# Attention on one NeuronCore: a turn's pairs moved to two partition halves, with 64x64 blocks on four quarters of TensorE

## The diff under test

`attention` is written anew on `turns`: one step now handles a turn `t`, two pairs at once. The two pairs of a turn stand side by side in the free dimension before the transposition (`xn[:, c]` is 128 tokens x (2 pairs x 64)), and after it on two partition halves, one pair each. All products are 64x64 blocks: the row half of the array is the pair (or the sequence), and the column half is chosen so that the four blocks of a group lie on the four quarters. `turn_probs` is a `matmul` against a 64x64 identity in place of a `transpose`. There is one buffer instead of two for most tiles, and one set of PSUM banks.

Biases no longer come by a row of ones: `bq` and `bk` are added in `copy_q` (ScalarE) and `copy_k` (VectorE), `bv` in `add_v`, and `bo` is added once to all of `H` by GpSimd (`add_bias`). The subtraction of the maximum moves into the exponent's `bias`, so that ScalarE reads the scores from PSUM, in one instruction per chunk. The mask is found from `v`'s two extra columns (`find_mask`) and multiplied on the output rows (`add_out`). Weights are loaded to both partition halves (15 loads for three), and the memsets of `prep` go, but for two small ones. Attention's semaphores are cleared after its barrier and given to the recurrence; `turn_norm` is given existing semaphores instead of new ones, and `rw` and `moe` get theirs ahead.

```diff
-    bank = lambda k, b: ps[:, 4 * k + b, :]
-    NPREP = 12
+    QB, KB, VB, SB, XB, HB, OB = 0, 1, 2, 4, 7, 4, 2
+    NPREP = 2
...
+    def add_bias(pool):
+        pool.wait_ge(s.loaded, 16 * s.n_loaded)
+        pool.wait_ge(m.ln.dve, 3)
+        h3 = H[:].rearrange("p (n d) -> p n d", d=D)
+        nc.gpsimd.tensor_tensor(h3, h3, bo[:].unsqueeze(1).broadcast_to([P, NP * NC, D]), ALU.add).then_inc(s.biased, 1)
...
+    def turn_x(pe, t):
+        pe.wait_ge(s.xn, t + 1)
+        if t:
+            pe.wait_ge(s.probs, 2 * t)
         for c in range(NC):
-            mm = pe.transpose(bank(k, 3)[0:D + 1, P * c:P * (c + 1)], xn[k][:, c, :], ident[:])
+            mm = pe.transpose(ps[:, XB, P * c:P * (c + 1)], xn[:, c].rearrange("p k d -> p (k d)"), ident[:])
         mm.then_inc(s.turned, 1)
...
+    def project_qk(pe, t):
+        pe.wait_ge(s.xt, t + 1)
+        if t:
+            pe.wait_ge(s.pt0, t)
         for j in range(2):
-            pe.matmul(bank(k, 1 + j)[0:D, 0:NC * P], wqk[:, D * j:D * (j + 1)], x, start=True, stop=True)
+            for r in HALVES:
+                mm = pe.matmul(ps[r, QB + j, 0:NC * P], wqk[r, D * j:D * (j + 1)], xt[r].rearrange("p c n -> p (c n)"), start=True, stop=True)
+        mm.then_inc(s.proj, 1)
+
+    def copy_q(act, t):
+        act.wait_ge(s.proj, t + 1)
+        nc.scalar.activation(qT[:].rearrange("p c n -> p (c n)"), ps[:, QB, 0:NC * P], ACT.Identity, bias=bqk[:, 0:1]).then_inc(s.q, 1)
+
+    def copy_k(dve, t):
+        dve.wait_ge(s.proj, t + 1)
+        nc.vector.tensor_scalar(kT[:].rearrange("p c n -> p (c n)"), ps[:, KB, 0:NC * P], bqk[:, 1:2], None, ALU.add).then_inc(s.k, 1)
+
+    def project_v(pe, t):
+        pe.wait_ge(s.xt, t + 1)
+        if t:
+            pe.wait_ge(s.free, t)
+        w = D + 3
         for c in range(NC):
-            mm = pe.matmul(bank(k, 3)[:, (D + 2) * c:(D + 2) * (c + 1)], xt[k][:, c, :], wv[:], start=True, stop=True)
-        mm.then_inc(s.proj, 1)
+            for b, h in enumerate(HALVES):
+                for k, r in enumerate(HALVES):
+                    mm = pe.matmul(ps[h, VB + k, w * c:w * (c + 1)], xt[r, c, D * b:D * (b + 1)], wv[r], start=True, stop=True)
+        mm.then_inc(s.projv, 1)
...
+    def scores(pe, t):
+        pe.wait_ge(s.q, t + 1)
+        pe.wait_ge(s.k, t + 1)
+        if t:
+            pe.wait_ge(s.ready, 2 * t)
+        k4 = kT[:].rearrange("p c (b n) -> p c b n", b=2)
         for c in range(NC):
             for b in range(2):
-                mm = pe.matmul(bank(k, c // 2)[D * b:D * (b + 1), 256 * (c % 2):256 * (c % 2) + T],
-                               q[:, 0, c, b, :], q[:, 1, :, b, :], start=True, stop=True)
+                for k, r in enumerate(HALVES):
+                    mm = pe.matmul(ps[HALVES[b ^ k], SB + 2 * k + c // 2, 256 * (c % 2):256 * (c % 2) + T],
+                                   qT[r, c, D * b:D * (b + 1)], k4[r, :, b, :], start=True, stop=True)
         mm.then_inc(s.scores, 1)
...
-        dve.wait_ge(s.centred, 2 * n + 1)
-        nc.vector.tensor_tensor(sc[k][:], src, bcast(top[k][:], T), ALU.subtract).then_inc(s.centred, 1)
+        dve.wait_ge(s.centred, 4 * t + 2 * k + 1)
+        nc.vector.tensor_scalar(low[k][:], top[k][:], -D ** -0.5, None, ALU.mult).then_inc(s.centred, 1)
+
+    def exponent(act, t, k):
+        act.wait_ge(s.centred, 4 * t + 2 * k + 2)
+        for c in range(NC):
+            a = nc.scalar.activation(pr[k][:, c, :], ps[:, SB + 2 * k + c // 2, 256 * (c % 2):256 * (c % 2) + T], ACT.Exp,
+                                     bias=low[k][:, c:c + 1], scale=D ** -0.5)
+        a.then_inc(s.probs, 1)
+
+    def turn_probs(pe, t):
+        pe.wait_ge(s.probs, 2 * t + 2)
+        pe.wait_ge(s.v, t + 1)
         for c in range(NC):
             for e in range(NC):
-                mm = pe.transpose(bank(k, c)[:, P * e:P * (e + 1)], pr[k][:, c, e, :], ident[:])
+                i = NC * c + e
+                for k in range(2):
+                    for h, r in enumerate(HALVES):
+                        mm = pe.matmul(ps[HALVES[h ^ k], 2 * k + i // 8, D * (i % 8):D * (i % 8 + 1)], pr[k][r, c, D * e:D * (e + 1)], ident[r, r],
+                                       start=True, stop=True)
         mm.then_inc(s.turnedp, 1)
...
+    def heads(pe, t):
+        pe.wait_ge(s.pt0, t + 1)
+        pe.wait_ge(s.pt1, t + 1)
+        w = D + 1
         for c in range(NC):
             for e in range(NC):
-                mm = pe.matmul(bank(k, 3)[:, (D + 1) * c:(D + 1) * (c + 1)], pt[k][:, c, e, :], v[k][:, e, :],
-                               start=(e == 0), stop=(e == NC - 1), skip_group_check=True)
+                for k in range(2):
+                    for b, r in enumerate(HALVES):
+                        mm = pe.matmul(ps[HALVES[b ^ k], HB + k, w * c:w * (c + 1)], pt[k][r, NC * c + e, :], v[r, k, e, 0:w],
+                                       start=(e == 0), stop=(e == NC - 1), skip_group_check=True)
         mm.then_inc(s.heads, 1)
...
+    def project_out(pe, t):
+        pe.wait_ge(s.ot, t + 1)
         for c in range(NC):
-            mm = pe.matmul(bank(k, 1)[:, D * c:D * (c + 1)], ot[k][:, c, :], wo[:], start=True, stop=True)
+            for b, h in enumerate(HALVES):
+                for k, r in enumerate(HALVES):
+                    mm = pe.matmul(ps[h, OB + k, D * c:D * (c + 1)], ot[r, c, D * (b ^ k):D * ((b ^ k) + 1)], wo[r], start=True, stop=True)
         mm.then_inc(s.out, 1)
...
+    def add_out(dve, t):
+        dve.wait_ge(s.out, t + 1)
+        dve.wait_ge(s.mask, 3 * t + 3)
+        nc.vector.tensor_tensor(y[:], ps[:, OB:OB + 2, 0:ROW].rearrange("p k (c d) -> p k c d", c=NC),
+                                mask[:].unsqueeze(3).broadcast_to([P, 2, NC, D]), ALU.mult).then_inc(s.masked, 1)
+        dve.wait_ge(s.masked, t + 1)
+        dve.wait_ge(s.biased, 1)
+        nc.vector.tensor_tensor(two(H, t), two(H, t), y[:].rearrange("p k c d -> p (k c d)"), ALU.add).then_inc(s.free, 1)
...
+                tensor=r([(-37, turn_x), (-1.8, project_qk), (29, scores), (41.3, project_v), (61.8, turn_probs), (94.5, heads),
+                          (99, turn_out), (129.5, project_out)]),
+                scalar=r([(-16.5, copy_xt), (7.8, copy_q), (53.7, of(exponent, 0)), (55.2, of(exponent, 1)), (74.7, copy_pt1),
+                          (122.6, copy_ot), (156.6, late(norm.square_step))]),
+                gpsimd=r([(264, late(norm.root))], add_bias),
+                vector=r([(-65.9, normalise), (16.4, copy_k), (35.1, of(centre, 0)), (41.3, of(centre, 1)), (44.5, add_v),
+                          (71.1, copy_pt0), (97.6, divide), (118.5, find_mask), (137.3, add_out), (151.6, late(norm.centre)),
+                          (172.3, late(norm.variance))], prep))
```

## What the kernel has to compute

```python
def _L0_attn_ref(src, Wq, bq, Wk, bk, Wv, bv, Wo, bo):   # src (32, 192, 64)
    q = src @ Wq.T + bq
    k = src @ Wk.T + bk
    v = src @ Wv.T + bv
    row_mask = (q[:, :, 0] != 0) & (k[:, :, 0] != 0)
    mask = row_mask[:, :, None]
    scores = jnp.einsum('bid,bjd->bij', q, k) * (1.0 / math.sqrt(64))
    scores = jnp.where(mask, scores, jnp.float32(-1000000000.0))
    prob = jax.nn.softmax(scores, axis=-1)
    prob = jnp.where(mask, prob, 0.0)
    out = jnp.einsum('bij,bjd->bid', prob, v)
    return out @ Wo.T + bo
```

## Baseline

| | us |
|---|---|
| median of three runs | 2432.28 |
| lowest, highest | 2428.01, 2445.88 |
| the profiled execution | 2429.59 |
| its span in the trace | 2427.8 |
| TensorE busy in the span | 1917.3 (79%) |
| VectorE busy | 1494.2 (62%) |
| ScalarE busy | 1037.1 (43%) |
| GpSimd busy | 162.7 (7%) |

### Profiler output for the unedited kernel

The page is one execution under the profiler, slowest core; times in us unless marked ns, Lnnn a source line. Parts: engine busy times, 40 slices in busy tenths (PEclk is TensorE's granted clock), DMA queues, the critical chain, the costliest instruction groups (busy, mean ns, idle before and its releaser), DMA issues. The chain is left out here.

```text
span 2427.8 us, 67497 instructions
## 1 busy us (share of the span) xinstructions
PE 1917.3 (79%) x30239; PEld 1479.5 (61%) x30239; DVE 1494.2 (62%) x3290; ACT 1037.1 (43%) x1817; POOL 162.7 (7%) x106
## 2 busy tenths in 40 slices
PE   5699777997779977799388687767767777667997
PEld 3466665666656666565266566656666666656775
DVE  7666666666656666565445577736676666654444
ACT  5646666456654566644133244431222222212332
POOL 4000000000000000000100212210000000020000
PEclk8899888998889988899689799978887778866998
DMA  2100001000010000000300000000000000000001
GB/s 81 45 1 3 3 3 41 1 3 3 3 40 2 3 3 3 2 1 5 80 1 1 1 3 4 3 2 2 2 2 2 2 1 2 2 1 1 1 1 26
DMA packets 20630, 23.42 MB, mean 10 GB/s; under 512 B 16773, under 2 KB 18822, under 8 KB 19653
## 3 DMA queue, kind: packets, MB, share of 16 engines
q1 hardware_dynamic: 20344, 19.12, 2.8%
HBM read 17.01 MB, written 2.10 MB: 8 GB/s over the span
## 5 line engine op out<-in xcount | busy, mean ns | idle before, releaser
L573 ACT ACTIVATE fno_V<-ps,fno_wb_col 128x512 f32<-128x512 f32 x256 | 164.2, 687 | 211.0 <-DVE fno_XS L521 211.0
L521 DVE BATCH_NORM_STATS2 fno_XS<-ps 128x6 f32<-128x512 f32 x256 | 165.8, 689 | 132.0 <-PE ps L474 132.0
L322 DVE COPY fno_stage<-ps 128x512 f32<-128x512 f32 x200 | 137.7, 691 | 135.0 <-PE ps L229 130.2
L290 ACT ACTIVATE fno_XS<-ps 32x288 f32<-32x288 f32 x256 | 170.9, 668 | 44.9 <-PE ps L257 36.3
L287 DVE COPY fno_XS<-ps 32x288 f32<-32x288 f32 x256 | 171.3, 669 | 28.0 <-PE ps L257 17.9
L474 PEld LDWEIGHTS ps<-fno_iy,fno_XS 48*128 48x128 f32 x2048 | 124.2, 187 | 104.0 <-issue 104.0
L296 ACT ACTIVATE fno_V<-fno_V,fno_agg 128x512 f32<-128x512 f32 x192 | 148.2, 807 | 4.1 <-DVE fno_agg L557 2.6
L474 PE MATMUL ps<-fno_iy,fno_XS 48*128 48x128 f32 x2048 | 148.7, 285 | 0.0
L471 PE MATMUL ps<-fno_V,fno_conv 64*64 64x512 f32 x1024 | 139.9, 616 | 0.6
L229 PE MATMUL ps<-fno_ident,fno_V 128*128 128x128 f32 x768 | 135.1, 305 | 0.0
L250 PE MATMUL ps<-fno_ident,fno_stage 128*128 128x128 f32 x300 | 66.5, 363 | 79.6 <-DVE fno_XS L287 66.2
(11 more groups left out here) (376 smaller groups left out, 4055.5 us busy)
## 6 DMA issues: line engine op xcount, KB each, us to landing
fno_W<-in_modes SPq DMA_DIRECT2D x4, 2304.0 KB, 8.5
out<-H SPq DMA_DIRECT2D x6, 256.0 KB, 4.6
H<-in_txt SPq DMA_DIRECT2D x4, 256.0 KB, 5.2
fno_V<-in_grid SPq DMA_DIRECT2D x2, 336.0 KB
fno_XS<-in_x SPq DMA_DIRECT2D x1, 512.0 KB
fno_V<-in_lifts SPq DMA_DIRECT2D x1, 512.0 KB
image_tokens<-fno_XS SPq DMA_DIRECT2D x16, 32.0 KB
H<-image_tokens SPq DMA_DIRECT2D x2, 256.0 KB, 3.7
```

The source lines that it names most:

```text
L290: return nc.scalar.activation(dst, src, ACT.Copy)
L322: nc.vector.tensor_copy(VB[t % 3].rearrange("p t n -> p (t n)"), ps[:, t % 3, :]).then_inc(s_vb, 1)
L521: nc.vector.bn_stats(stats[:, unit(p, s, e), :], ps[:, 4 + 2 * (s % 2) + e, :]).then_inc(s_st, 1)
L573: act.activation(V[:, 2 * p + e, 512 * s:512 * (s + 1)], ps[:, 4 + 2 * (s % 2) + e, :], ACT.Identity, bias=wb_col[:]).then_inc(s_vw, 1)
```

## Forecast, written ahead of the run

TensorE bounded attention before (20.56 us a turn); afterwards a ring of waits, 11.0 plus 2.0 for clock falls. Start, seven periods of 13.0 and tail save 62.7 us from 2429.59: forecast 2367, range 2357 to 2380.

## On the chip

The kernel now needs 2.9% less time.

The changed kernel took 2367.18 us (median of four runs, 2360.4 to 2370.19) against 2436.11 of before in the same measurement: ratio 0.9712 [0.9667, 0.9757]. A second measurement of the same code gave 2362.69 (six runs, 2357.44 to 2367.91), ratio 0.970 [0.9667, 0.9732]. The execution profiled first took 2360.4, the lowest of its four.

The account below looks back on a forecast made before the run.

Parts of the forecast that it names:

- TensorE's parts: Attention's TensorE steps with blocks on four quarters: 6.99 us a turn in sum, so TensorE is no longer the bound.
- my rounds of 72 ns: Price for attention's TensorE products: a round of four 64x64 quarters takes 72 ns at full clock, 124 at the lower.
- The ring: Attention's cycle of waits over TensorE, VectorE and ScalarE, from `heads` to the next turn's `heads`: 11.0 us at full clock.
- The clock: TensorE's clock in attention falls in most turns as it rests: 2.0 us more, 13.0 a turn, granted clock about 0.7.
- The start: Attention's turn 0: first `normalise` at 1186.35, then 15.5 us at the lower clock, so `heads`(0) starts at 1201.9.
- the table load: Load of 1.28 us in attention's turn 0, counted between the first `centre` and the exponents.
- The tail: Attention's end, from `heads` of turn 7 to the end of `root`: 9.0 us, ending at 1301.9.
- The clock stays up: Rival: `project_v` and `project_out` break TensorE's rest in attention, leaving 11.0 us a turn; time 2353, chance 0.15.
- The lower level throughout: Rival: the clock stays at its lower level for most of attention, 22.4 us more; time 2389, chance 0.10.
- Quarters don't overlap: Rival: each attention product runs for itself, slower than before; period about 22 decides, time 2454, chance 0.02.
- The row halves of one bank: Rival: in `project_qk`, `turn_probs`, `heads`, row halves writing one PSUM bank serialize, 4.1 us a turn; time 2400, chance 0.06.
- Turns overlap as the lists say: Rival denied this: an early wait blocks overlap of attention's turns, about 16 us each; time 2388, chance 0.05.

Follow-up runs that it names:

- experiment 2: Changed kernel plus one VectorE addition of 384 columns (0.56 us) a turn, between the two `centre`: 2385.02 us, ratio 0.979 to the kernel before.
- 3: Changed kernel plus the same VectorE addition of 384 columns a turn, but behind the norm's variance: 2363.28 us, ratio 0.9707 to the kernel before.
- 4: Changed kernel without `find_mask` and without the mask multiplication in `add_out`: 2363.99 us, ratio 0.9705 to the kernel before.
- experiment 11: Changed kernel with GpSimd's bias addition in eight parts, `turn_probs` split in two steps and two idle TensorE products a turn: 2351.27 us, ratio 0.9675.
- experiment 1: Changed kernel with the loops of `turn_probs` and `heads` reordered, all blocks of one quarter after one another: 2444.33 us, ratio 1.0049 to the kernel before.

## Looking back

### Why the prediction came out near, and where it missed

2367 was forecast and 2367.18 and 2362.69 were measured, but the number is better than its terms. Up to the last `root` 62.7 us were forecast and 73.75 found in the first trace:

- **TensorE's parts held.** `turn_probs` and `heads` 1.28 us each (forecast 1.31), `scores` 1.21 (1.09), `project_qk` 1.46 (1.50), `project_v` and `project_out` 0.56 to 0.58 (0.45). A run of 24 instructions ends some 0.1 us later than my rounds of 72 ns say.
- **The ring held.** 10.76 to 11.02 at the full clock for 11.0, with `add_out` between the two `centre`, and experiments 2, 3 and 4 move it as it should move, by 0.5 to 0.6 for 0.56. VectorE is busy for 8.0 us of a turn (forecast 8.6).
- **The clock was mis-sized: this is the term that failed.** Forecast: a fall in most turns, 2.0 us for each turn, 13.0. Found: marked falls in three of seven turns at 1.5 to 2.1 us and 11.69 on average, so 0.7 us a turn for 2.0, and a granted clock of 0.91 from 1196 to 1276 where I had said about 0.7. Seven times 1.3 us is 9.2. Which turns fall is not the same in every execution.
- **The start** came 3.8 us early (`heads` of turn 0 at 1198.09 for 1201.9). Some 2.0 of it is the clock, which rose inside turn 0 (`scores` 1.21 for 2.2, `turn_probs` 1.28 for 2.25). 1.3 is the table load, which I had put behind `centre`: at 1191.47 it ran beside `scores`. 0.6 is the first `normalise`, at 1185.76 for 1186.35. In six of nine traces VectorE then waited for GpSimd, and this was no term of mine at all: I had asked only when GpSimd's addition is done (1202.09 for 1201.7), not what VectorE may do beside it. The wait costs 6.3 us.
- **The tail** took 10.9 us for 9.0, being at the lower clock; I had priced it at the full one.
- 3.8 + 9.2 - 1.9 = 11.1 us by which the stage ended earlier than forecast; of these the stretch behind attention took back 4.3 in the first trace, and in six of nine traces the collision took 6.3. That leaves the sum where I put it by errors that cancel, which is luck: the mechanism was right, but the size of the clock's term was not, and the collision was missing.

**The rivals.** "The clock stays up" (2353) is not this kernel; experiment 11, with idle products and two other edits, has the clock at 1.00 and took 2351.27. The lower level throughout (2389) did not come; nearest to it is experiment 2 (2385.02), with a fall in six turns of seven. "Quarters don't overlap" gave 2454 and experiment 1 shows it at 2444.33 with periods about the 22 that I named as the deciding point. The row halves of one bank don't go one after the other: 72 instructions in 1.28 us are 18 rounds of four and not 36. The Trainium skill (TensorEngine Tiling (Array Packing), Gotcha 1: PSUM Pressure) says that different row tiles cannot access one PSUM bank simultaneously; where they write different partition halves, L941 and L961 disagree. Turns overlap as the lists say.

### What to carry to other kernels

Small blocks on four quarters paid here only where neighbours in the instruction stream stand on different quarters: at the lower clock the same products took 2.2 or 6.4 us. Once TensorE is off the bound, follow the ring over all engines, and price its rests in clock: a few idle products can be worth more than an operation taken away (2425.18 against 2464.57 in the kernel before; the mask left out gave nothing). Before moving work to GpSimd ask which VectorE operations with both ends in SBUF will start while it runs (here L924 and L900 were held), and keep it clear of them.

### What the hardware showed beyond that

- A small delay is made larger by the clock: 0.56 us in the ring cost 1.6 a turn, and 0.56 less gave nothing (2363.99 against 2362.69).
- A VectorE operation of 0.17 us lasted 6.5 us beside one GpSimd instruction.
- GpSimd's addition of a row to 128x3072 took 5.63 us in the slices of before, and 6.68 at the same place in all variants of the changed kernel, where the code of that step is the same. I did not find why.
